# Two heads of a pair in one step: row tiles, a shared ring of banks, and masks split between TensorE and GpSimd

## The chip, the cores and the metric

The kernel runs on one core of a Trainium2 chip. The metric is the device time of one execution in microseconds. Three executions of the kernel before took 3,007.46 to 3,008.17 us, median 3,007.95.

## What is computed

A pre-norm transformer block on x of shape 8 x 1024 x 256, in float32: causal attention with 16 heads of 16, then a feed-forward layer whose tokens are routed to 2 of 8 experts.

```python
x = x + attn(layernorm(x), qkv_w, qkv_b, out_w, out_b)
x = x + ffn(layernorm(x), router_scale, router_w, gating_w, linear_w, per_expert_scale)

# attn, for 8 sequences of 1024 tokens
qkv = (x @ qkv_w + qkv_b).reshape(b, s, 3, h, hd)
q, k, v = (qkv[:, :, 0], qkv[:, :, 1], qkv[:, :, 2])
logits = jnp.einsum('bqhd,bkhd->bhqk', q, k)
logits = jnp.where(causal_mask, -jnp.inf, logits) * scale
att = jax.nn.softmax(logits, axis=-1)
out = jnp.einsum('bhqk,bkhd->bqhd', att, v).reshape(b, s, d)
return out @ out_w + out_b
```

## The kernel before

The program has two parts. The first runs attention and the router, sequence by sequence; the second is a loop over 136 tiles of 128 routed rows through the experts. The order on each engine is written out by hand, and engines meet only at counting semaphores.

**Slots.** A sequence has 8 pairs of heads, so there are 64 slots (`s`, or `g` over all). In slot `g` the second pass of pair `g` runs beside the first pass of pair `g + 1`. A slot has 16 units `u`: key tile `kt = u // 2`, head `j = u % 2`.

**Operands.** GpSimd splits q and k in a high and a low half (`build_qk`, L409) and lays them in `Qa` and `Ka`: 48 rows of products and 2 rows for the maximum, padded to 64 per head, two heads in 128 rows. TensorE turns them (`round_`, L1088), and ScalarE and VectorE copy the turned banks to `QT`, `QTm` and `KT`. `QT` and `QTm` hold one tensor per head, with the other head's 64 rows at zero, so that a matmul over all 128 rows gives one head's scores.

**First pass.** `scores` (L1095) makes queries x keys into one of three banks `S1`. On a diagonal piece a second matmul, of the identity and the bf16 mask `mask_qk`, adds -1e30 above the diagonal (L1105). VectorE takes the maximum of each piece (`reduce_piece`, L687). The maxima go, negated, into two rows of `Qa` (`maxima_to_rows`), which is turned again.

**Second pass.** `shifted` (L1108) makes keys x queries less the maximum into three banks `S2`, again with an identity matmul on diagonal pieces (L1125, `mask_kq`). ScalarE takes exponentials into `probs` (L534). `values` (L1128) multiplies with V, which has a column of ones, in tiles of 32 output rows: tile `2 * h + j` for half `h` of the queries and head `j`, all in one bank `OB`, 12 groups of (`kt`, `h`) per slot. Each float32 matmul here is two instructions. ScalarE copies `OB`, TensorE turns it into `TB`, and VectorE divides (`normalise`).

**Beside.** Slots 1 to 4 also project two token tiles each for the next sequence and two of the output projection for the last. Slot 0 turns the last attention output, slot 6 the normalised rows and router logits, and slot 7 the ranks. VectorE does the norms and the routing between its reductions. GpSimd builds and scatters rows.

Banks: `S1` three, `S2` three, `TB` and `OB` one each.

## Time and profile before

| what | us |
|---|---|
| median of three runs | 3,007.95 |
| span of the profiled execution | 3,004.7 |
| TensorE busy in it | 2,843.1 (95%) |
| VectorE busy | 1,567.4 (52%) |
| ScalarE busy | 1,186.8 (39%) |
| GpSimd busy | 605.1 (20%) |

The profile is one execution. Busy time says how long an engine had an instruction in hand, and ends of matmuls are modelled, so two matmuls that follow at 0.3 us may each be listed with 0.47. The distance between two starts is the firmer measure. PE is TensorE, PEld its weight loads, DVE VectorE, ACT ScalarE, POOL GpSimd. "S" stands for the banks `S1` and `S2` together, since buffer numbers are left out.

### The profile page before, as it was taken

Reading aid. Unit: us, or ns where it says so; the run is one execution under the profiler, and the core shown is the slowest. Engines: PE = TensorE matmul, PEld = TensorE weight load, DVE = VectorE, ACT = ScalarE, POOL = GpSimd, SP = SyncE. Lnnn points to the kernel's source line nnn. Section 1 sums busy time; section 2 is a strip of 40 time slices with the busy share of each in tenths; the row PEclk is TensorE's granted clock in tenths of the full one; section 3 lists DMA queues with packets and bytes.
Section 4 is the critical chain, followed back from the end, with each engine's and each line's share of the span. In section 5 each row is a group of like instructions: output and inputs, shape, how many; then the busy total and the mean of one; then the engine's idle time right before and its main releaser. Section 6 shows DMA issues by size and latency. Waiting matters only on the chain. (4 is left out here: it accounts for less than half of the span.)

```text
span 3004.7 us, 51442 instructions
## 1 busy us (share of the span) xinstructions
PE 2843.1 (95%) x14432; PEld 1634.1 (54%) x14433; DVE 1567.4 (52%) x3986; ACT 1186.8 (39%) x2498; POOL 605.1 (20%) x818
## 2 busy tenths in 40 slices
PE   5999999999999999999999999998299999999994
PEld 3555555555555555555555555555166666666663
DVE  5666666666766676666667666665312122222211
ACT  0545544444544454444454454544022222222221
POOL 1101111221131121022112112212222222222221
PEclk8999999999999999999999999998599999999997
DMA  1000001000000100000010001003322222222224
GB/s 53 8 8 1 1 8 36 9 22 22 22 22 17 36 14 24 15 23 29 8 36 16 22 29 50 16 21 108 125 41 45 45 45 46 46 46 46 44 45 134
DMA packets 77762, 104.02 MB, mean 35 GB/s; under 512 B 7968, under 2 KB 72352, under 8 KB 76896
## 3 DMA queue, kind: packets, MB, share of 16 engines
q0 software_dynamic: 25824, 35.01, 6.9%
q1 hardware_dynamic: 51632, 62.04, 6.7%
q10 hardware_dynamic: 80, 4.19, 0.4%
q8 instruction: 113, 1.85, 0.3%
q14 instruction: 113, 0.93, 0.1%
HBM read 56.78 MB, written 52.83 MB: 36 GB/s over the span
## 5 line engine op out<-in xcount | busy, mean ns | idle before, releaser
L687 DVE TENSOR_REDUCE maxima<-S 128x1 f32<-128x512 f32 (+3 forms) x1536 | 802.2, 553 | 343.8 <-PE S L1105 197.5
L534 ACT ACTIVATE shared<-S 128x512 f32<-128x512 f32 (+3 forms) x1536 | 695.1, 490 | 554.0 <-PE S L1125 538.3
L1139 PE MATMUL OB<-shared,V 128*32 128x512 f32 (+3 forms) x3072 | 644.6, 500 | 0.0
L1122 PE MATMUL S<-QTm,KT 128*128 128x512 f32 (+3 forms) x1536 | 601.5, 432 | 7.9 <-issue 7.7
L1102 PE MATMUL S<-KT,QT 128*128 128x512 f32 (+3 forms) x1536 | 555.9, 400 | 18.2 <-DVE maxima L687 12.7
L1416 PE MATMUL S<-shared,xT 128*128 x1088 | 514.7, 596 | 1.2 <-DVE work L1373 0.7
L1102 PEld LDWEIGHTS S<-KT,QT 128*128 128x128 f32 x1536 | 297.7, 194 | 271.2 <-DVE maxima L687 208.8
L414 POOL CAST Qa<-shared 128x256 fp32r (+1 forms) x128 | 47.7, 400 | 1603.9 <-PE S L1092 1558.5
L1122 PEld LDWEIGHTS S<-QTm,KT 128*128 128x128 f32 x1536 | 301.3, 197 | 126.4 <-ACT shared L534 93.7
L1373 DVE TENSOR_TENSOR work<-work,S 128x512 f32<-128x512 f32 x136 | 93.5, 687 | 469.9 <-PE S L1416 469.9
L1318 POOL DMA_INDIRECT sums<-rows x136 | 211.3, 1554 | 598.2 <-DVE rows L1380 571.6
L1416 PEld LDWEIGHTS S<-shared,xT 128*128 128x128 f32 x1088 | 197.0, 191 | 141.3 <-issue 134.5
L525 ACT ACTIVATE QT<-TB 64x512 fp32r<-64x512 f32 x254 | 150.4, 592 | 308.3 <-PE TB L1092 306.8
L1346 ACT ACTIVATE work<-OB 128x512 f32<-128x512 f32 x136 | 81.3, 598 | 475.4 <-PE OB L1424 475.4
L1433 PE MATMUL S<-shared,work 128*128 x1088 | 257.6, 380 | 1.3 <-ACT work L1346 0.8
L1125 PE MATMUL S<-mask_kq,identb 128*128 128x128 bf16 x1024 | 237.6, 232 | 0.0
L1105 PE MATMUL S<-mask_qk,identb 128*128 128x128 bf16 x1024 | 234.2, 231 | 0.0
L1433 PEld LDWEIGHTS S<-shared,work 128*128 128x128 f32 x1088 | 196.2, 190 | 23.3 <-issue 2.3
L1059 PE MATMUL S<-shared,xT 128*128 128x512 f32 (+1 forms) x512 | 196.5, 510 | 9.1 <-DVE shared L673 6.4
L1380 DVE TENSOR_SCALAR rows<-S,rows 128x256 f32<-128x256 f32 x136 | 65.8, 484 | 189.6 <-PE S L1433 185.4
L1105 PEld LDWEIGHTS S<-mask_qk,identb 128*128 128x128 bf16 x1024 | 98.5, 96 | 115.8 <-issue 72.9
L1139 PEld LDWEIGHTS OB<-shared,V 128*32 128x32 f32 x3072 | 110.3, 108 | 92.4 <-issue 38.7
(170 smaller groups left out, 2567.7 us busy)
## 6 DMA issues: line engine op xcount, KB each, us to landing
rows<-routed SPq DMA_DIRECT2D x136, 129.0 KB, 2.0
shared<-x SPq DMA_DIRECT2D x8, 1024.0 KB, 5.6
sums<-shared SPq DMA_DIRECT2D x8, 1024.0 KB, 4.5
xin<-x SPq DMA_DIRECT2D x15, 512.0 KB, 4.0
shared<-gate_w SPq DMA_DIRECT2D x2, 2048.0 KB, 8.6
shared<-linear_w SPq DMA_DIRECT2D x4, 1024.0 KB, 6.1
shared<-gate_w SPq DMA_DIRECT2D x1, 3072.0 KB, 9.7
sums<-rows POOLq DMA_INDIRECT x136, 3.8
```

What stands on the lines that cost most here:

```text
L525: last = act.activation(dst[j][r, half * 512:(half + 1) * 512], bank[r, :], ACT.Copy)
L534: act.activation(probs[:, u % 4, lo:hi], S2[n % 3][:, lo % 512:(hi - 1) % 512 + 1], ACT.Exp, scale=float(HD) ** -0.5).then_inc(s_e, 1)
L687: dve.tensor_reduce(maxima[:, j, qt, piece:piece + 1], bank[:, 0:n], AX.X, ALU.max).then_inc(s_s1r, 1)
L1059: last = pe.matmul(bank[:, 0:hi - lo], xT[:, c, t % 2], wqkv[:, c, lo:hi], start=(c == 0), stop=(c == DC - 1))
L1102: last = pe.matmul(bank[:, 0:n], QT[par][j][:, qt * P:(qt + 1) * P], KT[par][:, lo:lo + n], start=True, stop=not diagonal)
L1105: last = pe.matmul(bank[:, n - P:n], identb[:], mask_qk[:], start=False, stop=True)
L1122: last = pe.matmul(bank[:, at:end], KT[par][:, kt * P:(kt + 1) * P], QTm[par][j][:, lo:hi], start=True, stop=not diagonal)
L1125: last = pe.matmul(bank[:, at:at + P], identb[:], mask_kq[:], start=False, stop=True)
L1139: last = pe.matmul(OB[q:q + 32, lo - h * 512:512], V[par][:, kt, j], probs[:, (2 * kt + j) % 4, lo:hi], start=(kt == 0), stop=(kt == HALF ...
L1318: pool.indirect_dma_start(sums[:, :], bass.IndirectOffsetOnAxis(ap=xe[:, r, D:D + 1].bitcast(I32), axis=0), ye[:, r, 0:D], None, compute_o ...
L1416: last = pe.matmul(gate_banks[r % 2][n][:, 0:HID], xT[:, c, r % 2], w, start=(c == 0), stop=(c == DC - 1))
L1433: last = pe.matmul(S1[r % 2][:, 0:D], actT[:, r % 2, c * P:(c + 1) * P], w, start=(c == 0), stop=(c == HC - 1))
```

## The change

A slot now has 12 steps of **both** heads. A step is one piece of the first pass (`MAX_PIECES`) or of the second (`EXP_PIECES`), at most 512 columns for each head.

- A step's two matmuls take 48 (first pass) or 50 (second) rows each, from partition 0 and from partition 64, as row tiles of 64 x 128. They write the two banks of a double bank. The zero-padded copies per head go, and `QT`, `QTm` and `KT` hold both heads.
- One VectorE reduction or one ScalarE exponential reads both banks.
- Six banks form three double banks `RING`. Every use of them, scores, turns, projections and router alike, takes the next one in a fixed order, and waits for the reader of the third use back. Turned queries and maxima are one copy of 1024 columns. ScalarE makes all turned copies, of keys too.
- The first pass keeps its causal mask as identity matmuls (`later_key`), two per diagonal step, over all 128 rows. The second pass drops it: GpSimd sets the diagonal block of `probs` to zero after the exponential, eight selects per slot, and `values` waits for them.
- `values` takes both query halves of a key tile at once. The query tiles are dealt to the halves as (0, 3, 4, 7) and (1, 2, 5, 6). `OB` has two banks, `probs` three buffers.
- A token tile's projection is one use of 768 columns with one bias addition. Output projections go two tiles at a time.
- In the expert loop banks are renamed only.

```diff
+        probs.append(sb("probs", [P, 2, S]))
...
-        S2 = [pb(f"S2_{i}", 512) for i in range(3)]
-        S1 = [pb(f"S1_{i}", 512) for i in range(3)]
-        TB = pb("TB", 512)
-        OB = pb("OB", 512)
+        RING = [pb(f"ring{i}", 1024) for i in range(3)]
+        OB = [pb(f"OB{i}", 512) for i in range(2)]
...
+        MAX_PIECES = [(qt, 0) for qt in (7, 6, 5, 4)] + [(qt, 1) for qt in (7, 6, 5, 4)] + [(qt, 0) for qt in (3, 2, 1, 0)]
+        EXP_PIECES = [(kt, h) for kt in range(NT) for h in range(kt // HALF, 2)]
+        SCORED_BY = (2, 4, 5, 6, 8, 9, 11, 12, 12, 12, 12, 12)
+        VALUES_AT = {0: 6, 1: 7, 3: 0, 5: 1, 7: 2, 9: 3, 10: 4, 11: 5}
+        HALVES = ((0, 3, 4, 7), (1, 2, 5, 6))
+        OUTPUT_AT, QUERIES_AT, KEYS_AT, SHIFTED_AT = 3, 6, (9, 11), 10
...
+                def mask(b, flags, s, kt):
+                    hold(s_act, Use(b, flags, s, "exp", EXP_PIECES.index((kt, kt // HALF))).taken)
+                    diagonal = probs[kt % 3][:, :, kt * P:(kt + 1) * P]
+                    pool.affine_select(out=diagonal, in_=diagonal, compare_op=ALU.is_ge, fill=0.0, base=0,
+                                       pattern=[[0, 2], [1, P]], channel_multiplier=-1).then_inc(s_mask, 1)
...
+                    act.activation(probs[kt % 3][:, :, lo:hi], scores_pair(use.bank, hi - lo),
+                                   ACT.Exp, scale=float(HD) ** -0.5).then_inc(s_act, 1)
...
-                dve.tensor_reduce(maxima[:, j, qt, piece:piece + 1], bank[:, 0:n], AX.X,
-                                  ALU.max).then_inc(s_s1r, 1)
+                scores = scores_pair(use.bank, n)
+                dve.wait_ge(s_filled, use.filled)
+                dve.tensor_reduce(maxima[:, :, qt, piece], scores, AX.X, ALU.max).then_inc(s_dve, 1)
...
-                    last = pe.matmul(bank[:, 0:n], QT[par][j][:, qt * P:(qt + 1) * P], KT[par][:, lo:lo + n],
-                                     start=True, stop=not diagonal)
-                    if diagonal:
-                        last = pe.matmul(bank[:, n - P:n], identb[:], mask_qk[:], start=False, stop=True)
+                    pe.wait_ge(use.free_sem, use.free)
+                    for j in range(2):
+                        r = slice(j * ROWS, j * ROWS + PRODUCTS)
+                        last = pe.matmul(use.bank[:, j * 512:j * 512 + n], QT[par][r, qt * P:(qt + 1) * P],
+                                         KT[par][r, lo:hi], start=True, stop=not diagonal)
+                    for j in range(2 if diagonal else 0):
+                        last = pe.matmul(use.bank[:, j * 512 + n - P:j * 512 + n], identb[:], later_key[:],
+                                         start=False, stop=True)
+                    last.then_inc(s_filled, 1)
...
+                    for j in range(2):
+                        r = slice(j * ROWS, j * ROWS + SCORED)
+                        last = pe.matmul(use.bank[:, j * 512:j * 512 + hi - lo], KT[par][r, kt * P:(kt + 1) * P],
+                                         QTm[par][r, lo:hi], start=True, stop=True)
...
-                        if diagonal:
-                            last = pe.matmul(bank[:, at:at + P], identb[:], mask_kq[:], start=False, stop=True)
...
+                    pe.wait_ge(s_mask, g * NT + kt + 1)
...
+                            for j in range(2):
+                                q = 32 * (2 * half + j)
+                                tiles = pick(probs[kt % 3][:, j].rearrange("p (t n) -> p t n", n=P))
+                                last = pe.matmul(OB[par][q:q + 32, first * P:end * P], V[par][:, kt, j], tiles,
+                                                 start=(kt == 0), stop=(kt == (7, 6)[half]))
```

How TensorE's instructions stand early in a slot. Before, inside unit 3, with the first value groups of key tile 0 (S1, S2: banks; 32x512: 32 output rows, 512 columns):

```order
L1122 MATMUL S2_1<-QTm0_1,KT0 128x512
L1102 MATMUL S1_2<-KT1,QT1_0 128x384
L1105 MATMUL S1_2<-mask_qk,identb 128x128
L1139 MATMUL OB<-shared,V0 32x512 x2
L1102 MATMUL S1_0<-KT1,QT1_1 128x512
L1139 MATMUL OB<-shared,V0 32x512 x2
L1102 MATMUL S1_1<-KT1,QT1_1 128x384
L1105 MATMUL S1_1<-mask_qk,identb 128x128
L1122 MATMUL S2_2<-QTm0_0,KT0 128x256
L1125 MATMUL S2_2<-mask_kq,identb 128x128
```

After, steps 2 and 3, up to the value group of key tile 0 (ring: double banks; OB0: output bank; in brackets the semaphores that the instruction waits for, by engine that reads the ring):

```order
L1159 MATMUL ring0<-KT1,QT1 128x512 [waits ring_read_by_vector,ring_read_by_scalar]
L1159 MATMUL ring0<-KT1,QT1 128x512
L1162 MATMUL ring0<-later_key,identb 128x128 x2
L1173 MATMUL ring1<-QTm0,KT0 128x384 [waits ring_read_by_vector]
L1173 MATMUL ring1<-QTm0,KT0 128x384
L1159 MATMUL ring2<-KT1,QT1 128x384 [waits ring_read_by_scalar]
L1159 MATMUL ring2<-KT1,QT1 128x384
L1162 MATMUL ring2<-later_key,identb 128x128 x2
L1173 MATMUL ring0<-QTm0,KT0 128x512 [waits ring_read_by_vector]
L1173 MATMUL ring0<-QTm0,KT0 128x512
L1211 MATMUL OB0<-shared,V0 32x512 [waits o_copied,v_built,probs_masked,ring_read_by_scalar]
L1211 MATMUL OB0<-shared,V0 32x512 x3
```

Each head's score of a piece was a matmul of its own with its own mask and bank. Now two stand together in one ring bank, masks follow only in the first pass, the value group is one of both halves, and what wants a bank waits for the reader of the third use back.

ScalarE, which empties the banks of the second pass, late in a slot. Before, from the copies of the second half of a later pair's turned queries (QT0, 64 rows per head) to those of the next pair's turned queries with maxima (QTm1; the other head's rows are VectorE's):

```order
L525 ACTIVATE QT0_0<-TB 64x512
L525 ACTIVATE QT0_1<-TB 64x512
L534 ACTIVATE shared<-S2_0 128x384
L534 ACTIVATE shared<-S2_1 128x384
L534 ACTIVATE shared<-S2_2 128x256
L525 ACTIVATE QTm1_0<-TB 64x512
L534 ACTIVATE shared<-S2_0 128x256
L534 ACTIVATE shared<-S2_1 128x128
L525 ACTIVATE QTm1_0<-S1_0 64x512
```

After, from the turned queries (QT1, 1024 columns) to the end of the slot, where keys (KT1) and maxima (QTm0) are copied too:

```order
L604 ACTIVATE QT1<-ring1 128x1024
L617 ACTIVATE shared<-ring0 128x2x512
L617 ACTIVATE shared<-ring1 128x2x512
L617 ACTIVATE probs<-ring2 128x2x384
L608 ACTIVATE KT1<-ring0 128x512
L617 ACTIVATE shared<-ring1 128x2x256
L604 ACTIVATE QTm0<-ring2 128x1024
L617 ACTIVATE shared<-ring0 128x2x128
L608 ACTIVATE KT1<-ring1 128x512
```

The copies of 64 rows x 512 became copies of 128 x 1024, the keys' copies came over from VectorE, and all of them read ring banks in turn with the exponentials.

## Rows read from the trace of the kernel before

**Rows 1.** The page: engines' busy time, and TensorE's busy tenths in forty slices.
```profile
PE 2843.1 (95%) x14432; PEld 1634.1 (54%) x14433; DVE 1567.4 (52%) x3986; ACT 1186.8 (39%) x2498; POOL 605.1 (20%) x818
...
PE   5999999999999999999999999998299999999994
```

**Rows 2.** Windows: stretch, length, each engine's busy us (instructions), clock, DMA share, GB/s.
```profile
1061.00:1317.20 256.20, 252.04 (x1432) 140.01 (x1431) 172.56 (x461) 123.14 (x261) 48.55 (x83) 0.99 0.07 22
1120.60:1154.60 34.00, 34.00 (x187) 18.96 (x186) 21.31 (x48) 15.21 (x32) 7.26 (x13) 1.00 0.05 16
1256.70:1283.10 26.40, 26.40 (x159) 14.02 (x158) 20.14 (x56) 14.58 (x31) 3.30 (x9) 1.00 0.21 61
2170.00:2965.00 795.00, 793.58 (x2982) 489.21 (x2982) 158.77 (x271) 200.22 (x408) 208.20 (x134) 1.00 0.29 44
```

**Rows 3.** Timeline, TensorE, a plain slot: start us, us, engine, line, operation, operands.
```profile
1256.67 0.48 PE L1122 MATMUL S<-QTm,KT 128*128 128x512 f32 x1
1256.98 0.40 PE L1102 MATMUL S<-KT,QT 128*128 128x512 f32 x1
1257.22 0.23 PE L1105 MATMUL S<-mask_qk,identb 128*128 128x128 bf16 x1
1257.26 0.47 PE L1102 MATMUL S<-KT,QT 128*128 128x512 f32 x1
...
1258.29 0.23 PE L1105 MATMUL S<-mask_qk,identb 128*128 128x128 bf16 x1
1258.45 1.05 PE L1139 MATMUL OB<-shared,V 128*32 128x512 f32 x4
1259.43 0.50 PE L1102 MATMUL S<-KT,QT 128*128 128x512 f32 x1
...
1261.12 0.23 PE L1105 MATMUL S<-mask_qk,identb 128*128 128x128 bf16 x1
...
1263.00 0.84 PE L1139 MATMUL OB<-shared,V 128*32 128x384 f32 x4
1263.77 0.38 PE L1102 MATMUL S<-KT,QT 128*128 128x256 f32 x1
...
1268.98 0.66 PE L1092 MATMUL TB<-ident,Qa 128*128 128x128 f32 x4
1269.39 0.47 PE L1122 MATMUL S<-QTm,KT 128*128 128x512 f32 x1
```

**Rows 4.** Timeline, TensorE, the last slot, where two value groups stand together.
```profile
2078.66 1.07 PE L1139 MATMUL OB<-shared,V 128*32 128x128 f32 x8
2079.66 0.43 PE L1081 MATMUL S<-r_chosen,not_before 128*128 128x64 f32 x2
```

**Rows 5.** The page's costliest groups: count, then busy us and mean ns.
```profile
L1122 PE MATMUL S<-QTm,KT 128*128 128x512 f32 (+3 forms) x1536 | 601.5, 432 | 7.9 <-issue 7.7
...
L1102 PEld LDWEIGHTS S<-KT,QT 128*128 128x128 f32 x1536 | 297.7, 194 | 271.2 <-DVE maxima L687 208.8
```

**Rows 6.** Groups by form, VectorE: the first pass's maxima.
```profile
L687 DVE TENSOR_REDUCE maxima<-S 128x1 f32<-128x512 f32 x768 | 510.9, 686 | 235.0 <-PE S L1102 133.1 <-PE S L1105 95.4 <-DVE r_count L804 1.3
...
L687 DVE TENSOR_REDUCE maxima<-S 128x1 f32<-128x128 f32 x256 | 68.1, 285 | 9.2 <-PE S L1105 7.3 <-DVEq L679 0.3
```

**Rows 7.** Groups by form, ScalarE: the exponentials.
```profile
L534 ACT ACTIVATE shared<-S 128x512 f32<-128x512 f32 x768 | 441.9, 600 | 99.2 <-PE S L1125 94.8
...
L534 ACT ACTIVATE shared<-S 128x128 f32<-128x128 f32 x256 | 69.6, 272 | 202.4 <-PE S L1125 202.0
```

**Rows 8.** Timeline, VectorE, the same plain slot.
```profile
1261.39 0.56 DVE L687 TENSOR_REDUCE maxima<-S 128x1 f32<-128x384 f32 x1 [0.35 <-PE S L1105]
```

**Rows 9.** Waits in the plain slot: us in total, times, longest.
```profile
PEld S L1102 <- DVE maxima L687: 3.8, 6, 0.8
```

**Rows 10.** Groups by form, GpSimd: a select at the start.
```profile
L374 POOL TENSOR_SCALAR_AFFINE_SELECT mask_kq<-mask_kq 128x128 bf16<-128x128 bf16 x1 | 0.3, 292 | 0.1
```

**Rows 11.** Windows: a stretch behind the last slot (columns as in rows 2).
```profile
2086.50:2097.00 10.50, 7.08 (x22) 5.03 (x23) 1.01 (x4) 2.39 (x4) 7.89 (x9) 0.53 0.86 298
```

More of the change, by code:

```diff
@@ new lines, in preln_attention_then_routed_ffn @@
+        first = [use for m in range(HALF) for use in (("xturn", m), ("qkv", 2 * m), ("qkv", 2 * m + 1))]
+        first += [("kt", 0), ("kt", 1), ("qt", 0)] + [("max", c) for c in range(STEPS)]
+        first += [("qm", 0), ("qt", 1), ("kt", 2), ("kt", 3)]
+        FIRST, FIRST_COUNTS, end = count_uses(
+            [(place - len(first) + 33, use, True) for place, use in enumerate(first)], ENDING)
+        assert [(e, n - FIRST_COUNTS[e]) for e, n in end] == ENDING and len(first) <= 33
+        final = [("o", 0)] + [(name, m) for name in ("aturn", "add", "hturn") for m in range(HALF)]
@@ L458, in sequence, with scatter @@
-                def sequence(b, before, behind, routed_before):
-                    for s in range(PAIRS):
-                        slot(b, s, before, behind)
-                        if s < NT // 2 and routed_before:
-                            if s == 0:
+                def scatter(t, k):
+                    pool.indirect_dma_start(
+                        routed[:, :], bass.IndirectOffsetOnAxis(ap=slot_index[k][:, t:t + 1], axis=0),
+                        rows[k][:, t, :], None).then_inc(s_scat, 16)
@@ L1050, in turn_h @@
-                def turn_h(b, m):
-                    turn(lambda r: rows[0][:, 2 * m + r, 0:D], s_hturn, s_hcopy, b * HALF + m)
-                def project(b, t, i, position, bank):
-                    lo, hi = QKV_HALVES[i]
-                    pe.wait_ge(s_xcopy, 1 + b * HALF + t // 2 + 1)
-                    pe.wait_ge(s_s1r, position + 1)
-                    for c in range(DC):
-                        last = pe.matmul(bank[:, 0:hi - lo], xT[:, c, t % 2], wqkv[:, c, lo:hi],
-                                         start=(c == 0), stop=(c == DC - 1))
-                    last.then_inc(s_qkvp, 1)
@@ new lines, in turn_attn, with turn_h, project @@
+                def turn_attn(use, m):
+                    turn(use, lambda r: attn[:, PLACE[2 * m + r]])
+                def turn_h(use, m):
+                    turn(use, lambda r: rows[0][:, 2 * m + r, 0:D])
+                def project(use, t):
+                    if not use.untouched:
+                        pe.wait_ge(use.free_sem, use.free)
+                    for lo, hi in ((0, 512), (512, 3 * D)):
+                        for c in range(DC):
+                            last = pe.matmul(use.bank[:, lo:hi], xT[:, c, t % 2], wqkv[:, c, lo:hi],
+                                             start=(c == 0), stop=(c == DC - 1))
+                    last.then_inc(s_filled, 1)
@@ new lines, in project_out, with router_logits @@
+                def project_out(use, m):
+                    pe.wait_ge(use.free_sem, use.free)
+                    for r in range(2):
+                        t = 2 * m + r
+                        for c in range(DC):
+                            last = pe.matmul(use.bank[:, r * D:(r + 1) * D], turned_all[:, c, t * P:(t + 1) * P],
+                                             wout[:, c], start=(c == 0), stop=(c == DC - 1))
+                    last.then_inc(s_filled, 1)
+                def router_logits(use):
+                    pe.wait_ge(use.free_sem, use.free)
@@ L1128, in values, with turn_rows @@
-                def values(g, par, kt, h):
-                    pe.wait_ge(s_e, 3 + g * NP + parts_before(2 * kt + 2))
-                    if kt == 0 and h == 0:
+                              start=True, stop=True).then_inc(s_filled, 1)
+                def turn_rows(use, src, first, tiles):
+                    pe.wait_ge(use.free_sem, use.free)
+                    for i in range(tiles):
+                        tile = src[:, first + i].rearrange("p j r -> p (j r)").bitcast(F32)
+                        last = pe.transpose(use.bank[:, i * P:(i + 1) * P], tile, ident[:])
+                    last.then_inc(s_filled, 1)
@@ new lines, in values @@
+                    for n in range(2):
+                        for half in range(2):
+                            runs = query_runs(half, kt)
+                            if n >= len(runs):
+                                continue
+                            first, end, pick = runs[n]
+                            for j in range(2):
[3 more added lines that the diff above has]
+                                                 start=(kt == 0), stop=(kt == (7, 6)[half]))
@@ L1180, in sequence @@
                 def sequence(b, before, behind):
+                    flags = before, behind
                     for s in range(PAIRS):
```

1086 lines of the change are left out of this document (552 added, 534 removed).

## The prediction

> **What bounds the kernel now.** I read the page's shares and its forty slices first [rows 1], then stretches of the trace as windows [rows 2]. TensorE is busy for 95% of the span, at nine tenths and more in nearly every slice, and in the stretches below at 0.99 to 1.00 of full clock. The attention blocks take about the first 2,070 us: 8 sequences of 8 "slots", a slot being one pair of heads. Eight slots of a middle sequence take 256.2 us, and in them TensorE is busy 252.0, VectorE 172.6, ScalarE 123.1. A slot with little beside it takes 26.4 us, and TensorE is busy for all of it. The expert loop behind (795 us shown) is also TensorE's, and the change only renames its banks, so I take it as unchanged. The question is therefore what a slot costs on TensorE, and what waits appear once TensorE has less to do.
>
> Since the ends of matmuls are modelled, I price by the distance from start to start in the timeline of that plain slot [rows 3]. A 512-column score costs 0.31 us (1256.67 to 1256.98) or 0.24 (1256.98 to 1257.22), and a mask behind it 0.04 (1257.22 to 1257.26). A group of value matmuls, which sit in 32-column tiles, costs 0.98 us at 512 columns (1258.45 to 1259.43) and 0.77 at 384 (1263.00 to 1263.77); by the same step of 0.21 that is 0.56 and 0.35 at 256 and 128. The mask ahead of such a group costs 0.16 instead of 0.04 (1258.29 to 1258.45), so entering another tile shape costs 0.12. A transpose costs 0.41 / 4 = 0.10.
>
> **The change, part by part, for one plain slot of 26.4 us.** Counts are from the code.
>
> *Values.* Before, 12 groups per slot: six of 512 columns, two each of 384, 256 and 128, that is 6 x 0.98 + 2 x (0.77 + 0.56 + 0.35) = 9.2 us, plus 12 x 0.12 = 1.4 for entering. After, both halves of the queries go into one group of four column tiles, the tiles dealt out so that the longer half has 512, 512, 384, 384, 256, 256, 128, 128 columns: 2 x (0.98 + 0.77 + 0.56 + 0.35) = 5.3, plus 8 x 0.12 = 1.0. That four tiles run side by side is in the trace: where two groups already stand in a row, 8 matmuls of 128 and 512 columns take 1.00 us together [rows 4], against 0.35 + 0.98 in sequence. Saved: 10.6 - 6.3 = 4.3 us.
>
> *Scores and masks.* What is left of the slot is 26.4 - 10.6 for values - 28 transposes at 0.10-0.11 (3.0) = 12.8 us, for 48 score matmuls and 32 masks (24 scores per pass, 1536 / 64 [rows 5], and by the code 16 masks per pass), or 0.27 per score with its masks. After, the two heads of a step are two matmuls on rows 0 to 63 and 64 to 127 of the array, into two banks. If they run side by side, 24 pairs cost what 24 matmuls did: 24 x 0.27 = 6.5, and the 16 masks of the first pass stay at about 0.05 = 0.8. The 16 masks of the second go to GpSimd. Saved: 12.8 - 7.3 = 5.5 us. No row shows two row tiles side by side. The bounds are 0.24 per pair (0.7 us less per slot) and two full matmuls per pair (6.5 us more). I take the first kind, since the nearest row, the column tiles [rows 4], shows independent parts of the array overlapping.
>
> *Changes of tile shape.* Scores become 64-row tiles, while masks, transposes and projections stay whole. In a plain slot 8 diagonal steps go to a whole-array mask and back (16 changes), and the turning of queries, keys, maxima and output adds 6, so 22 that weren't there. At 0.12 each, the nearest row, that is 2.6 us. The bounds are 0 (a whole-array matmul may join without emptying the array) and 0.24 (the next weights can't be loaded ahead either, about another 0.12). TensorE's own work is then 26.4 - 4.3 - 5.5 + 2.6 = 19.2 us.
>
> The Trainium skill, "TensorEngine Tiling (Array Packing)", Tiling Modes (Key Properties), says that changing the tiling mode drains TensorE, which speaks against keeping the masks on it: by that rule all 22 changes cost the 0.12 that the trace shows for the value groups. This case's trace agrees for column tiles and shows nothing for row tiles.
>
> *Readers and ring.* Before, second-pass scores, first-pass scores and turns had banks of their own. Now three double banks serve all 29 uses of a plain slot in strict order, so use n waits until use n-3 is read. VectorE's read of 512 columns takes 0.686 us and of 128 0.285 [rows 6], so 1.045 ns per column and 0.15 fixed; a pair of 512 takes 1.22, and the 12 of a slot 9216 x 1.045 ns + 12 x 0.15 = 11.4. ScalarE: 0.600 and 0.272 [rows 7], so 0.854 ns per column and 0.163 fixed, 9.8 us per slot for the exponentials, and it takes over the copies of turned keys and maxima from VectorE (1.2 and 1.0 us). From 20.1 busy VectorE falls to about 16, and ScalarE stays near 14.5: neither fills 19.2 us. But the first five steps hold eight of the twelve first-pass reads: 4 x 1.22 + 1.22 + 0.95 + 0.69 + 0.42 = 8.2, the normalisation of the last pair in the middle, 0.8, and a lap from freed bank to read. That lap is 0.05 to the matmul, its 0.24, masks, and 0.27 from the mask's start to the read (1261.12 to 1261.39 [rows 3, 8]), about 0.7, and it is bare where the output's turn stands in the ring: 9.0 + 2 x 0.6 = 10.2 us. TensorE's own work there is 13 pairs (3.5), three value groups (1.7), output (0.4), 8 masks (0.4) and 12 changes (1.4) = 7.4. So 2.8 us of waiting appear. Later in the slot the reads are shorter and TensorE has more to do between them, so I add none there. Today the waits are short: in the plain slot 3.8 us of weight loads wait for VectorE while matmuls run [rows 9]. Slot after: 19.2 + 2.8 = 22.0 us.
>
> *GpSimd.* It gets 8 selects of 2 x 128 columns per slot, between exponential and values. One of 128 columns took 0.292 us [rows 10], so about 0.5 each, 4 us on an engine busy for 3.3 of 26.4 us. Value groups stand two steps behind their exponential (3 us or more), so I price this at nothing. Where a build or a DMA issue stands ahead of a select the cover thins, which is a rival.
>
> **Sum.** 64 x (26.4 - 22.0) = 282 us off the profiled 3,004.7: 2,723. Slots with projections (34.0 us) carry the same 7.6 us extra. It hides part of the waiting, and VectorE's small links add to it elsewhere; I let these cancel. The median of the runs stands 3.3 above the profile's span, which I add to it and to every time below, so **2,726 us**.
>
> **Rivals.**
> (B) Changes between row tiles and whole array cost nothing: own work 16.6 us, waits 2.8, slot 19.4, 64 x 7.0 = 448 off, **2,560 us**. For it: transposes and scores follow each other today without loss. Against: the value groups.
> (C) The two row tiles don't overlap. TensorE gets 6.5 us more, of which 1.5 fill waits: slot 27.0, 64 x 0.6 = 38 over today, **3,046 us, slower**. It decides once a pair costs over about 0.45 us. Nothing in the trace speaks for it.
> (D) The clock. Where TensorE waits often, at the end of attention, it was busy 7.1 of 10.5 us and was granted 0.53 of full speed [rows 11], about its lower level of 1.2 GHz. If waits brought that for a third of each slot, the 16.6 us of streaming would grow by 5.5 and the slot to 27.5: **3,078 us, slower**. Against: the expected busy share is 19.2 / 22.0 = 87%, in gaps of about 1 us.
> (E) GpSimd's mask comes late behind its builds and DMA issues, so values wait, and ScalarE behind them for a free buffer: 2 us per slot, **2,854 us**.
> (F) The weight loads of a pair go one behind the other: 2 x 0.194 = 0.39 us [rows 5] against a step of 0.31, 0.08 more, 24 x 0.08 = 2 us per slot, **2,854 us**.
> The Trainium skill, "TensorE: Matmul & The Clock Gate", Part 3 (Measured speedup vs the span model), gives 3.07 times for four row tiles and not four; as an estimate from that page a pair would cost 1.3 times a single matmul, 24 x 0.27 x 0.3 = 1.9 us per slot. No run here shows it.
>
> **How the numbers follow.** Forecast 0.52, B 0.22, E 0.09, F 0.09, C 0.05, D 0.03. The forecast's own bounds (changes at 0 or 0.24, waits at 1 or 4 us per slot) give 2,560 and 2,890 by the changes alone, 2,610 and 2,800 by the waits alone, 2,450 and 2,970 by both together. The range of 2,520 to 2,880 holds the forecast with nearly all of one bound at its end, B, E and F, and leaves out C and D. Differences under 0.2% (6 us) can't be told from none. Faster 0.92, same 0.01, slower 0.07.
>
> **What would show it.** Pairs: the two score matmuls of a step start within 0.02 us, and the next step 0.24 to 0.31 later. Changes: score start to mask start exceeds 0.24 and mask to next score 0.04, by about 0.12 each. Values: a group of 512 stays at 0.98. Ring: new TensorE idle time behind VectorE's reductions, over 1 us per slot, gathered in the first five steps, and none behind GpSimd. Clock: 0.97 or more through the slices of attention. The forecast falls if pairs run in sequence, if a slot's TensorE waits exceed 4 us, or if the clock drops.

## The result, and the profile after

The changed kernel takes 3,067.65 us (median of four runs, 3,064.48 to 3,073.05) against 3,008.06 before (four executions too): 1.020 times as long, 95% interval 1.0185 to 1.0214. The forecast was 2,726 us, range 2,520 to 2,880. It was wrong, and on the other side.

The page of the profiled execution (span 3,067.4 us) has TensorE's busy time, its tenths in forty slices and the granted clock in tenths:

```profile
PE 2789.4 (91%) x15200; PEld 1518.4 (50%) x15201; DVE 1273.4 (42%) x2666; ACT 1100.4 (36%) x1602; POOL 816.3 (27%) x1344
...
PE   6999999899999989999998999998389999999994
...
PEclk8796877788678678867877886776699999999997
```

Against [rows 1], VectorE's busy time falls by 294 us. TensorE's falls by 54 only, where the forecast takes 64 x (26.4 - 19.2) = 461 of work from it. The third row is the surprise: the clock stands at six to nine tenths through attention. Before, attention stood at 0.99 to 1.00 [rows 2]. The mean over the span is 0.822, and it was 0.971.

The same in windows (columns as in [rows 2]): eight slots of a middle sequence, a slot without projections (the plain slot of the forecast), two slots of the last sequence that follow each other with nearly the same work, and slot 6 of two other sequences.

```profile
1127.10:1396.73 269.63, 250.34 (x1531) 128.56 (x1527) 137.11 (x296) 112.51 (x149) 75.11 (x148) 0.76 0.06 21
1298.19:1328.87 30.68, 28.82 (x172) 13.93 (x168) 16.38 (x37) 13.17 (x17) 6.39 (x15) 0.61 0.17 53
1962.59:1988.74 26.15, 24.11 (x181) 12.45 (x177) 13.70 (x21) 13.20 (x17) 10.33 (x19) 0.89 0.06 21
1988.74:2020.35 31.61, 30.60 (x180) 15.45 (x177) 13.89 (x21) 13.14 (x17) 10.31 (x19) 0.66 0.05 18
824.43:858.94 34.51, 31.23 (x179) 15.63 (x175) 19.62 (x48) 13.28 (x17) 7.77 (x17) 0.60 0.01 3
1369.12:1396.77 27.65, 24.25 (x179) 12.21 (x175) 19.53 (x48) 13.13 (x17) 7.77 (x17) 0.81 0.02 4
```

The plain slot takes 30.68 us where it took 26.4, at a clock of 0.61, which is TensorE at its lower level (1.2 GHz) for 2 x 0.39 = 78% of it. The last four rows price that. The second slot of the last sequence takes 5.46 us more than the first with no more work, and has 2 x 0.34 x 31.61 = 21.5 us at the lower level where the first has 2 x 0.11 x 26.15 = 5.8. So a microsecond at the lower level costs 5.46 / 15.7 = 0.35 us. The pair of slots 6 gives 6.86 / 17.1 = 0.40 in the same way, and the run with full rows below gives 126 us for 417 us less at the lower level, 0.30. Over the span, the lower level takes 2 x 0.178 x 3,067.4 = 1,092 us after and 2 x 0.029 x 3,004.7 = 174 before, and 918 x 0.35 = 320 us (275 to 370 by the other two prices). **With the clock of before the changed kernel would take about 2,750 us**, by an estimate that leaves 2,700 to 2,790 open. The forecast lies inside, but no run shows that time.

What stands around a fall of the clock, inside the plain slot (windows):

```profile
1300.00:1314.00 14.00, 14.00 (x82) 7.20 (x80) 7.91 (x22) 5.51 (x7) 2.46 (x6) 0.50 0.03 4
1320.00:1322.00 2.00, 1.17 (x12) 0.57 (x14) 1.97 (x4) 1.02 (x1) 0.31 (x1) 1.00 0.03 8
1322.00:1324.00 2.00, 1.10 (x10) 0.42 (x6) 1.84 (x4) 1.02 (x1) 0.84 (x3) 0.65 0.00 0
1324.00:1326.00 2.00, 1.99 (x10) 0.77 (x10) 1.97 (x4) 0.41 (x1) 0.00 (x0) 0.50 0.01 4
```

The clock falls behind 4 us in which TensorE is busy for a little over half. But in the 14 us of the first row it stays at 0.50 although TensorE is busy throughout. (In between it came back to 1.00.) So waits are near the fall, and busy time alone does not bring the clock back.

The waits are where they were expected and small. TensorE's matmuls waiting, from 110 to 2,070 us (us in total, times, longest), and two of these waits in the first steps of a slot, from the timeline:

```profile
PE ring L1159 <- DVE maxima L767: 79.4, 159, 1.8
...
PE ring L1147 <- DVE maxima L767: 18.2, 35, 1.0
PE ring L1173 <- DVE maxima L767: 16.7, 31, 1.3
```

```profile
1321.69 0.50 PE L1159 MATMUL ring<-KT,QT 48*128 48x512 f32 x2 [0.63 <-DVE maxima L767]
1323.72 0.79 PE L1159 MATMUL ring<-KT,QT 48*128 48x512 f32 x2 [0.90 <-DVE maxima L767]
```

That is 114 us, or 1.8 per slot. All of TensorE's idle time in the eight slots is 269.63 - 250.34 = 19.3 us, 2.4 per slot. Three groups of the page answer the remaining questions: VectorE's reduction of both heads, the GpSimd select, and the kept masks.

```profile
L767 DVE TENSOR_REDUCE maxima<-ring 128x2 f32<-128x1024 f32 (+3 forms) x768 | 710.6, 954 | 553.2 <-PE ring L1159 318.2
...
L504 POOL TENSOR_SCALAR_AFFINE_SELECT shared<-shared 128x256 f32<-128x256 f32 x384 | 159.7, 416 | 1184.0 <-ACT shared L617 1174.8
...
L1162 PE MATMUL ring<-later_key,identb 128*128 128x128 bf16 x1024 | 178.5, 269 | 0.0
```

VectorE's twelve reductions of a slot take 0.954 us on average, where the prediction had 11.4 / 12 = 0.95. A select takes 0.416 us, where it had about 0.5. The 1,024 masks are 16 per slot, all of the first pass. What one costs is read below from the distance between starts, since its listed 0.269 is modelled.

### The profile page after: what moved, and what is told of

It is laid out like the page before. It is cut to its first block and busy times, and to the rows that moved or that the text cites. A ratio compares the mean times of both kernels' runs of the same rounds, so it can differ in the third digit from the quotient of the medians.

```text
span 3067.4 us, 49352 instructions
## 1 busy us (share of the span) xinstructions
PE 2789.4 (91%) x15200; PEld 1518.4 (50%) x15201; DVE 1273.4 (42%) x2666; ACT 1100.4 (36%) x1602; POOL 816.3 (27%) x1344
## 5 line engine op out<-in xcount | busy, mean ns | idle before, releaser
L767 DVE TENSOR_REDUCE maxima<-ring 128x2 f32<-128x1024 f32 (+3 forms) x768 | 710.6, 954 | 553.2 <-PE ring L1159 318.2
L617 ACT ACTIVATE shared<-ring 128x1024 f32<-128x1024 f32 (+3 forms) x576 | 466.3, 810 | 616.1 <-PE ring L1173 537.9
L1471 PE MATMUL ring<-shared,xT 128*128 x1088 | 513.4, 594 | 1.2 <-DVE work L1428 0.7
L1159 PE MATMUL ring<-KT,QT 48*128 48x512 f32 (+3 forms) x1536 | 381.0, 506 | 102.6 <-DVE maxima L767 87.2
L1173 PE MATMUL ring<-QTm,KT 50*128 50x512 f32 (+3 forms) x1536 | 405.3, 529 | 33.5 <-DVE maxima L767 17.5
L1211 PE MATMUL OB<-shared,V 128*32 128x256 f32 (+2 forms) x3328 | 398.7, 534 | 0.2 <-ACT shared L617 0.2
L1471 PEld LDWEIGHTS ring<-shared,xT 128*128 128x128 f32 x1088 | 196.6, 191 | 140.5 <-issue 133.6
L1488 PE MATMUL ring<-shared,work 128*128 x1088 | 257.6, 380 | 1.3 <-ACT work L1401 0.8
L1488 PEld LDWEIGHTS ring<-shared,work 128*128 128x128 f32 x1088 | 196.2, 190 | 23.3 <-issue 2.2
L1109 PE MATMUL ring<-shared,xT 128*128 128x512 f32 (+1 forms) x512 | 196.5, 530 | 2.7 <-ACT xT L592 2.7
L1109 PEld LDWEIGHTS ring<-shared,xT 128*128 128x128 f32 x512 | 99.3, 204 | 100.3 <-issue 81.1
```

Source lines behind the costliest of these rows:

```text
L617: act.activation(probs[kt % 3][:, :, lo:hi], scores_pair(use.bank, hi - lo), ACT.Exp, scale=float(HD) ** -0.5).then_inc(s_act, 1)
L767: dve.tensor_reduce(maxima[:, :, qt, piece], scores, AX.X, ALU.max).then_inc(s_dve, 1)
L1109: last = pe.matmul(use.bank[:, lo:hi], xT[:, c, t % 2], wqkv[:, c, lo:hi], start=(c == 0), stop=(c == DC - 1))
L1159: last = pe.matmul(use.bank[:, j * 512:j * 512 + n], QT[par][r, qt * P:(qt + 1) * P], KT[par][r, lo:hi], start=True, stop=not diagonal)
L1173: last = pe.matmul(use.bank[:, j * 512:j * 512 + hi - lo], KT[par][r, kt * P:(kt + 1) * P], QTm[par][r, lo:hi], start=True, stop=True)
L1211: last = pe.matmul(OB[par][q:q + 32, first * P:end * P], V[par][:, kt, j], tiles, start=(kt == 0), stop=(kt == (7, 6)[half]))
```

## The experiments

Two theories stand behind the expectations, and a null:

- **G**: the clock falls where TensorE waits about 1 us for VectorE, so the waits cost far more than their length.
- **S**: it falls because the array has too little to do. In the first four runs S put this to the changes of tile shape, whatever the waits; from the fifth on, to how many of the array's rows and columns take part over time. In this second form a wait counts too, since nothing takes part in it.
- **N**: the clock hangs on neither.

Each ratio is to the kernel before as timed beside the run (3,003.6 to 3,008.2 us). The half reads and the run without masks leave out part of the work, so their results are not those of the kernel.

| kernel | median us | ratio to before | clock |
|---|---|---|---|
| before | 3,008 | 1 | 0.971 |
| changed | 3,067.7 | 1.020 | 0.822 |
| half reads by VectorE | 2,718.4 | 0.905 | 0.915 |
| no first-pass masks | 2,982.1 | 0.993 | 0.828 |
| masks as 64-row tiles | 2,931.6 | 0.975 | 0.860 |
| first-pass pieces spread | 3,058.1 | 1.016 | 0.829 |
| before, value halves joined | 2,902.2 | 0.966 | 0.966 |
| five whole-array fillers | 2,875.0 | 0.957 | 0.920 |
| five row-tile fillers | 3,044.3 | 1.012 | 0.846 |
| full rows | 2,941.4 | 0.980 | 0.885 |
| before, scores on 64 rows | 3,625.9 | one run | 0.900 |
| full rows, fillers | 2,827.8 | 0.941 | 0.941 |
| and masks as 64-row tiles | 2,793.2 | 0.930 | 0.945 |
| and more fillers | 2,765.9 | 0.9205 | 0.969 |

### Half reads: take the waits away

```diff
-                scores = scores_pair(use.bank, n)
+                scores = scores_pair(use.bank, n // 2)
```

> The changed kernel, but VectorE's twelve reductions per slot read only half of each head's columns (the other half is left out of the maximum), so a 512-pair read takes about 0.69 us instead of 1.22. TensorE's work is untouched. In the changed kernel the clock fell to half for 960 of the 2,049 us between the first and the last output turn. Theory G (gap): it falls because TensorE waits for VectorE in the first steps of each slot, about 1 us in one stretch. Then the half-clock time shrinks below 300 us, the mean clock rises to 0.93 or more, and the time is about 2,780 us (plain slot about 24). Theory S (streaming): it falls because paired and emptied tiles stream too few columns per microsecond, waits or not. Then the mean clock stays under 0.87 and the time above 2,950 us.

Measured 2,718.4 us, ratio 0.9052 (0.9032 to 0.9071), clock 0.915. Same matmuls, 349 us less. G is nearer than the first form of S, whose clock stays low, though the clock is short of G's 0.93 and the time below its 2,780. The waits take 114 us in all, so most of the gain is clock: the time at the lower level falls from 1,092 to 2 x 0.085 x 2,721.2 = 463 us. So fewer waits do raise the clock of this kernel. The second form of S has room for that, as the same matmuls stand in less time. The run also gives TensorE's own work at full clock, in the plain slot as a window and as the timeline of its matmuls (columns as in [rows 2] and [rows 3]; x2 is one pair):

```profile
1091.54:1111.68 20.14, 19.50 (x172) 10.23 (x168) 11.82 (x37) 12.80 (x18) 6.35 (x16) 1.00 0.25 80
```

```profile
1093.69 0.50 PE L1159 MATMUL ring<-KT,QT 48*128 48x512 f32 x2 [0.18 <-DVE maxima L767]
1094.13 0.28 PE L1162 MATMUL ring<-later_key,identb 128*128 128x128 bf16 x2
1094.35 0.51 PE L1173 MATMUL ring<-QTm,KT 50*128 50x512 f32 x2
1094.78 1.07 PE L1211 MATMUL OB<-shared,V 128*32 128x256 f32 x12
1095.78 0.44 PE L1159 MATMUL ring<-KT,QT 48*128 48x384 f32 x2
...
1109.40 0.45 PE L1173 MATMUL ring<-QTm,KT 50*128 50x384 f32 x2
1109.69 0.35 PE L1159 MATMUL ring<-KT,QT 48*128 48x384 f32 x2
```

Busy 19.50 us; the forecast had 19.2. A pair of 384 columns is followed by the next pair after 0.29 us (1109.40 to 1109.69), so the two row tiles of a pair run side by side. A pair of 512 ahead of another tile shape takes 0.43 to 0.44, which is 0.19 over the 0.24 of [rows 3], or 0.12 over its 0.31. Two masks and the way back take 0.22, which is 0.14 over 2 x 0.04. The first value group takes 1.00.

### No masks, masks as row tiles, pieces spread

No first-pass masks at all:

```diff
-                    for j in range(2 if diagonal else 0):
-                        last = pe.matmul(use.bank[:, j * 512 + n - P:j * 512 + n], identb[:], later_key[:],
-                                         start=False, stop=True)
```

> The changed kernel with the first pass's causal masks left out (16 identity matmuls per slot, and 16 changes between row tiles and the whole array). At full clock this takes about 8 x (0.07 + 0.15 + 0.2) = 3.4 us of TensorE time out of a slot. Theory G: the waits for VectorE at the slot's start stay or grow, so the clock stays at 0.80 to 0.84 and the time falls by about 64 x 3.4 to 2,850 us. Theory S: with fewer drains the array streams more columns per microsecond, the mean clock rises to 0.90 or more, and the time falls to about 2,720 us.

Measured 2,982.1 us, 0.993 (0.991 to 0.995), clock 0.828. The clock is as G said, but the time fell by 86 us where 218 was expected. The same waits of TensorE's as above:

```profile
PE ring L1159 <- DVE maxima L767: 81.5, 155, 1.8
PE ring L1170 <- DVE maxima L767: 53.4, 108, 1.6
PE ring L1147 <- DVE maxima L767: 38.2, 55, 1.4
```

173 us, 59 more than in the changed kernel: beside VectorE's reads, freed TensorE time turns into waiting. So the masks' price does not simply add up here, and with less work for TensorE the clock does not rise, where the first form of S had 0.90 or more.

Masks as row tiles on the head's own 64 rows, two per head, each adding half of the mask's 128 rows of output:

```diff
-                    for j in range(2 if diagonal else 0):
-                        last = pe.matmul(use.bank[:, j * 512 + n - P:j * 512 + n], identb[:], later_key[:],
-                                         start=False, stop=True)
+                    for k in range(2 if diagonal else 0):
+                        for j in range(2):
+                            r = slice(j * ROWS, (j + 1) * ROWS)
+                            last = pe.matmul(use.bank[:, j * 512 + n - P:j * 512 + n], pick_rows[k][r, :],
+                                             later_key[k][r, :], start=False, stop=k == 1)
```

> The changed kernel with the first pass's masks as row tiles: for each head two 64-row matmuls of 128 columns, each adding the mask on half of the output rows, so the tile shape does not change between score and mask. The mask work stays (two concurrent pairs per diagonal step, about 0.11 to 0.2 us), the 16 changes of shape per slot go. Theory G: the clock stays at 0.80 to 0.85, and the time falls by 64 x (2.5 to 3) us to about 2,890. Theory S: clock 0.88 or more, time about 2,780 us. If changes of shape cost nothing, the time stays within 20 us of 3,067.

Measured 2,931.6 us, 0.9753 (0.9734 to 0.9772), clock 0.860: above G's 0.80 to 0.85, below S's 0.88, and slower than both times named. The kernel gains 136 us. The time at the lower level falls from 1,092 to 2 x 0.140 x 2,933.7 = 821 us, so by the price of 0.35 some 95 of the 136 are clock. With the masks' work kept in the array the clock is higher than without masks. The timeline at full clock also prices the change of shape:

```profile
1065.04 0.45 PE L1165 MATMUL ring<-KT,QT 48*128 48x384 f32 x2
1065.33 0.29 PE L1170 MATMUL ring<-later_key,pick_rows 64*128 64x128 bf16 x4
1065.42 0.37 PE L1165 MATMUL ring<-KT,QT 48*128 48x256 f32 x2
```

Pair and masks take 0.38 us here, and 0.37 + 0.22 = 0.59 with whole-array masks behind the same pair (from 1095.78 to 1096.37 in the half-read run). Two changes less are 0.21 us less, or 0.10 for one, if the mask's work itself costs the same in both forms.

First-pass pieces spread over more steps:

```diff
-        SCORED_BY = (2, 4, 5, 6, 8, 9, 11, 12, 12, 12, 12, 12)
+        SCORED_BY = (1, 2, 4, 5, 6, 7, 9, 10, 12, 12, 12, 12)
```

> The changed kernel with the twelve first-pass pieces spread over nine steps, (1, 2, 4, 5, 6, 7, 9, 10, 12) done by step instead of (2, 4, 5, 6, 8, 9, 11, 12). Same instructions in another order. Theory G: fewer VectorE reads stand in a row at the slot's start, the 1 us waits there shrink, the clock rises to 0.88 or more and the time falls below 2,980 us. Theory S: the clock stays within 0.02 of 0.82 and the time within 40 us of 3,067.

Measured 3,058.1 us, 1.016 (1.0119 to 1.020), clock 0.829, S's numbers. The largest waits:

```profile
PE ring L1159 <- DVE maxima L767: 73.1, 113, 1.9
PE ring L1173 <- DVE maxima L767: 37.4, 102, 1.1
```

Their sum of 110 against 96 for the same two lines of the changed kernel shows that the waits only moved. This run decides nothing.

### The values alone, in the kernel before

```diff
-                                if halves:
-                                    values(g, par, u // 2 - 1, halves.pop(0))
```

The two value groups of a key tile then stand in one row.

> The kernel before with one edit: the two value groups of a key tile stand together, so up to eight value matmuls run in four column tiles side by side. Banks, zero-padded operands, masks and readers stay as before. By the rows of before a plain slot saves the overlap of the two groups (for key tiles 0 to 3 the shorter of 0.98 and 0.98, 0.77, 0.56, 0.35 us, together 2.7) and four entries at 0.12 (0.5): 3.2 us, 64 x 3.2 = 200 us. Gap theory (G: the clock falls where TensorE waits about 1 us for VectorE): VectorE is busy for 20 of the 23 us that are left, TensorE begins to wait for it, and the mean clock falls from 0.971 to below 0.93: 2,860 to 2,960 us. Work theory (S: it falls where the streamed matmuls fill few rows and columns of the array): each stretch of other work stays full-array, value tiles get denser, so the clock stays at 0.96 or more: about 2,810 us.

Measured 2,902.2 us, 0.9658 (0.9642 to 0.9674), clock 0.966. Its plain slot as a window, then two value groups and a wait in its timeline:

```profile
1194.24:1218.76 24.52, 23.80 (x158) 13.43 (x156) 19.91 (x56) 14.57 (x33) 3.27 (x9) 1.00 0.20 61
```

```profile
1197.36 1.04 PE L1102 MATMUL S<-KT,QT 128*128 128x512 f32 x2 [0.62 <-DVE maxima L687]
...
1198.40 1.07 PE L1139 MATMUL OB<-shared,V 128*32 128x512 f32 x8
1199.40 0.39 PE L1122 MATMUL S<-QTm,KT 128*128 128x256 f32 x1
```

Eight value matmuls take 1.00 us, as four did, so the price of the values holds. The slot fell by 1.9 us, not 3.2: VectorE is busy for 19.9 of 24.5 us, and TensorE now waits for it. Those waits (0.7 us per slot) did not lower the clock. That is the first evidence against G, in a kernel whose scores use the whole array, but a weak one, since the changed kernel has more of them (1.8). S had the clock right and the time, 2,810 us, wrong; the time lies in G's range, but with a clock that G had below 0.93.

### Fillers: the same time, more or less of the array

Five unread matmuls of 512 columns per slot, ahead of the waits of first-pass steps 1 to 5, first over the whole array, then on 48 rows:

```diff
+                                if 1 <= c <= 5:
...
+                                    pe.matmul(OB[par][0:P, :], QT[1 - par][0:P, 0:P],
+                                              KT[1 - par][0:P, 0:512], start=True, stop=True)
```

> The changed kernel with five matmuls more in each slot, one ahead of the wait of each of the first-pass steps 1 to 5: whole array, 128 rows by 128 columns of weights, 512 columns, into the output bank that is not in use; nothing reads them. They add 5 x 0.24 = 1.2 us of TensorE work per slot (77 us in all) where it waits 1 to 2.6 us for VectorE. G: the waits are filled, the mean clock goes from 0.822 to 0.92 or more and the time falls although the work grows: 2,780 to 2,900 us. S: the same sign, since the whole array works, so this run alone doesn't tell them apart. Null theory (N: the clock does not hang on these waits): clock within 0.02 of 0.822, time 3,070 to 3,160 us.

> The same five matmuls in the same places, but as one row tile each: 48 rows of the array instead of 128, so 3/8 of the work in the array in the same time, and no change of tile shape against the scores around them. G: as good as the whole-array filler or better (no changes of shape): clock within 0.02 of that run, 2,750 to 2,880 us. S: the array's work hardly grows, clock below 0.87, time above 2,980 us. N: clock within 0.02 of 0.822, 3,070 to 3,160 us.

Whole array: 2,875.0 us, 0.9568 (0.9546 to 0.9589), clock 0.920. **Work added, 193 us less than the changed kernel.** On 48 rows: 3,044.3 us, 1.0121 (1.0085 to 1.0156), clock 0.846, as S said. N had 0.822 within 0.02 for both and is out. The waits of the whole-array run and of the 48-row run:

```profile
PE ring L1147 <- DVE maxima L767: 20.7, 45, 0.6
PE ring L1159 <- DVE maxima L767: 18.6, 26, 1.2
...
PE ring L1173 <- DVE maxima L767: 13.3, 53, 0.4
```

```profile
PE ring L1159 <- DVE maxima L767: 38.4, 83, 1.3
PE ring L1173 <- DVE maxima L767: 33.4, 80, 0.8
PE ring L1147 <- DVE maxima L767: 19.4, 41, 0.6
```

One doubt remains: 53 us of waits against 91, since a whole-array filler also changes the tile shape and takes longer. The next run has no such doubt.

### Full rows: the same matmuls, more rows

```diff
-                        r = slice(j * ROWS, j * ROWS + PRODUCTS)
+                        r = slice(j * ROWS, (j + 1) * ROWS)
...
-                        r = slice(j * ROWS, j * ROWS + SCORED)
+                        r = slice(j * ROWS, (j + 1) * ROWS)
```

> The changed kernel, whose score matmuls now take all 64 rows of their row tile instead of 48 and 50. The rows added hold zeros in the queries' operand, so the scores are the same, and as many matmuls of as many columns run at the same places; GpSimd clears the two rows of maxima once more per slot (one small fill). Only the rows of the array that take part in a pair of scores grow, from 96 and 100 to 128. S (the clock hangs on how much of the array works): mean clock from 0.822 to 0.86 or more, time 2,880 to 3,010 us. G (it hangs on the waits for VectorE alone) and N (neither): nothing is changed in the waits, clock within 0.015 of 0.822, time within 20 us of 3,068.

Measured 2,941.4 us, 0.9797 (0.9781 to 0.9814), clock 0.885: 126 us off the changed kernel for multiplying by zeros. Eight slots of a middle sequence, and TensorE's waits:

```profile
1064.99:1320.91 255.92, 231.43 (x1531) 119.34 (x1527) 137.69 (x296) 111.59 (x149) 75.39 (x156) 0.84 0.07 22
```

```profile
PE ring L1163 <- DVE maxima L771: 90.7, 171, 1.8
PE ring L1177 <- DVE maxima L771: 39.5, 82, 1.3
PE ring L1151 <- DVE maxima L771: 21.4, 48, 0.6
```

And a pair of 384 columns with its mask, at full clock:

```profile
1810.03 0.44 PE L1163 MATMUL ring<-KT,QT 64*128 64x384 f32 x2
1810.40 0.29 PE L1166 MATMUL ring<-later_key,identb 128*128 128x128 bf16 x2
```

The pair takes 0.37 us up to its mask, as it did on 48 rows (1095.78 to 1096.15 in the half-read run), so at full clock the rows added cost no time. GpSimd also clears the maxima's two rows once per slot. There are as many matmuls as in the changed kernel (x1531), but the clock is 0.84 instead of 0.76 and the stretch 13.7 us shorter. TensorE waits for 152 us instead of 114, and is busy for 90% of the stretch instead of 93%. G alone and N have no place for that; S has.

### Scores on 64 rows, in the kernel before

```diff
-                    last = pe.matmul(bank[:, 0:n], QT[par][j][:, qt * P:(qt + 1) * P], KT[par][:, lo:lo + n],
+                    rows_of = slice(j * ROWS, (j + 1) * ROWS)
+                    last = pe.matmul(bank[:, 0:n], QT[par][j][rows_of, qt * P:(qt + 1) * P], KT[par][rows_of, lo:lo + n],
```

The second pass has the same edit.

> The kernel before, with each score matmul on its own head's 64 rows instead of all 128 (the rows left out hold zeros in the queries' operand, so the scores are the same). Half of the array works in a score, and masks, transposes and values stay as they are. TensorE gets up to 80 changes of tile shape per slot more, so it never waits for VectorE; at 0.1 to 0.2 us each the time goes to 3,400 to 3,900 us at full clock. S: the mean clock falls from 0.971 to below 0.90 though no wait for VectorE is left. G: TensorE has no waits, so the clock stays at 0.96 or more.

3,625.9 us, clock 0.900. Three slots, the first with projections, the second plain, the third at the end of a sequence:

```profile
1530.28:1571.25 40.97, 40.97 (x186) 19.69 (x185) 21.69 (x49) 15.61 (x33) 7.18 (x13) 1.00 0.04 14
1956.67:1990.87 34.20, 34.20 (x158) 15.59 (x157) 20.77 (x57) 15.09 (x32) 3.23 (x9) 0.95 0.14 47
2035.65:2089.75 54.10, 54.10 (x164) 22.97 (x163) 22.08 (x64) 15.34 (x31) 2.45 (x7) 0.54 0.01 2
```

TensorE is busy for every microsecond of the third slot, and its clock is 0.54. So the clock falls without any wait in that slot. But in slots with projections, whose matmuls are whole-array, it stays at 1.00, and the mean came out at 0.90, not below it. The fall is in the right direction and smaller than S named. The time isn't an argument, since it holds the changes of shape. They also leave the array with less to do, so this single run doesn't tell thin scores from changes of shape; it only shows that waits are not needed for a low clock.

### Together

Full rows and the five whole-array fillers; then the masks as 64-row tiles too:

> The changed kernel with both edits that add work in the array: all 64 rows of each row tile, and the five whole-array matmuls ahead of the waits of the first-pass steps 1 to 5. S: the two add up: clock 0.94 or more, time 2,780 to 2,850 us. G: the rows do nothing, so it is as the whole-array filler alone: clock within 0.015 of 0.920, time within 20 us of 2,875.

> As the run with full rows and filler, and the first-pass masks as 64-row tiles too (each of 128 rows of output in two pieces of 64), which spares the 16 changes of tile shape around them. At full clock the masks as tiles are worth about what they were in the changed kernel, 136 us less the share of the clock: 1 to 2 us per slot. S: more of the slot is waiting and less is whole-array work, so the clock is 0.01 to 0.03 below the run before it; time 2,700 to 2,800 us, the fastest of all. G: clock 0.90 or more, the same time.

2,827.8 us, 0.9412 (0.9397 to 0.9428), clock 0.941; and 2,793.2 us, 0.9299 (0.9283 to 0.9314), clock 0.945. Rows add to fillers, as S says and G does not. With tiled masks S named a clock 0.01 to 0.03 lower, and it came out 0.004 higher: a miss. The tiled masks give 35 us here and 136 at the low clock.

In the last, the slots where the clock still fell get more fillers:

```diff
+                                    for _ in range(3 if s in (0, 7) else 2 if s == 6 else 1):
```

> The fastest kernel so far (full rows, filler, masks as 64-row tiles: 2,793 us, clock 0.945) with more whole-array matmuls in the slots around the end of a sequence, where its clock still falls: three ahead of each of the five waits in the last and the first slot, two in the last but one, 25 per sequence more, 25 x 8 x 0.24 = 48 us of work. S: half of it fills waits and the clock goes to 0.96 or more, which gives back some 60 us: 2,740 to 2,795 us. G and N: the waits there are short, so the work adds 20 to 48 us at a clock within 0.005 of 0.945.

2,765.9 us, 0.9205 (0.9186 to 0.9224), clock 0.969. This is the fastest kernel that does the whole work, 8% under the kernel before, with 505 matmuls that nobody reads (16,729 matmuls on its page, 16,224 on that of the tiled masks alone). The clock is S's, and G's and N's 0.945 is missed. Its clock row, eight slots, and the plain slot:

```profile
PEclk8999999999999999999999999985999999999997
```

```profile
1354.09:1376.96 22.87, 21.32 (x199) 11.42 (x195) 16.61 (x37) 12.91 (x18) 6.44 (x16) 1.00 0.22 71
973.77:1205.55 231.78, 215.68 (x1723) 119.68 (x1720) 138.59 (x296) 111.50 (x150) 75.13 (x157) 0.98 0.08 24
```

231.78 us stand against 256.20 before [rows 2] and 269.63 in the changed kernel.

## Why the prediction was wrong, by its own steps

**The clock (rival D, given 0.03) failed.** "Clock: 0.97 or more through the slices of attention" was the forecast's condition, and it was 0.6 to 0.9. The forecast put the clock's cost at nothing, and it is about 320 us. D's price of 3,078 us is close to the 3,068 measured, and that is luck. D let waits bring the lower level for a third of each slot, at 5.5 us; measured are 2 x 0.24 = 48% of the eight slots, at an estimated 320 / 64 = 5.0. And waits are only part of the cause. I argued from a busy share of 87% that the clock would hold. The share came out at 93%, with the slower clock in it, and the clock fell all the same. Full rows raised the clock while waits grew, and the kernel before with thin scores had a clock of 0.54 at 100% busy. Shorter reads, which take waits away, raised it as well. What I didn't see is what the change takes out of the array. By the prediction's own prices it cuts scores, masks and values from 23.4 to 13.6 us per slot, a pair has 96 or 100 rows at work where each of its two matmuls had 128, and half of the whole-array masks go; waits, turns and changes of shape take up the rest of the slot. That the kernel before kept its clock through its padding fits the run with its scores on 64 rows, which has the changes of shape in it too, so it is not shown by itself.

The Trainium skill, "TensorE: Matmul & The Clock Gate", Part 1 (The HAM clock gate), says that a monitor of PE's activity passes the full clock or half of it, by how busy PE was recently. The trace agrees on the two levels: 1.00 and 0.50 in the short windows above, and 0.65 where the clock changes. But "busy" is not the profile's busy time: with full rows TensorE was busy for less of the stretch and had the higher clock, and there the measurement decides.

**Changes of tile shape**: about right. I took 0.12 each. Against the 0.24 of [rows 3], at full clock it is 0.19 going into a mask and 0.14 coming back, 22 x 0.165 = 3.6 us for 22 changes. Against the same steps with tiled masks it is 0.10, or 2.3 us. The 2.6 us foretold lie between. Rival B (free changes) is out. The rule of the Trainium skill, "TensorEngine Tiling (Array Packing)", Tiling Modes (Key Properties), is that a change of mode drains TensorE. These figures, 0.10 to 0.19 us for a change, agree with it for row tiles too.

**Pairs**: right. Two row tiles cost one step, 0.29 us for 384 columns; C is out, since in C a pair costs over 0.45 without a change of shape behind it. F, with 0.08 more for each pair, isn't seen either: a single matmul of 384 columns takes 0.28 (1260.84 to its mask at 1261.12, from the timeline of [rows 3]). **Values**: right, 1.00 us for a full group, in both kernels. **Own work at full clock**: 19.50 us against 19.2, in the half-read run.

**Waits**: 2.8 us per slot foretold, 1.8 measured by releaser and 2.4 as idle time, gathered in the first steps, behind VectorE's reductions. A slower TensorE waits less: with full rows, at the higher clock, the three rows above come to 152 / 64 = 2.4. The slot's sum of 22.0 us can't be seen in the changed kernel, which has no plain slot at full clock. With five fillers it is 22.99 at full clock:

```profile
1163.00:1185.99 22.99, 21.76 (x178) 11.09 (x174) 16.66 (x37) 12.93 (x18) 6.49 (x16) 1.00 0.21 69
```

(Full rows and fillers, the plain slot as a window.) **GpSimd** (rival E): the select took 0.416 us, 0.5 foretold. No wait of TensorE's matmuls for it is in the changed kernel's list, but the loads of the values' weights waited 33.8 + 4.7 us for it from 110 to 2,070 us. That is at most 0.6 us per slot, where E had 2; E as priced is out.

So each part that a run shows lies near its price, and the clock, which had none, adds about 320 us. The sum of the parts by itself is shown by no run: 2,750 us is the measured time less the estimate for the clock.

## What to carry to other kernels

Before a change thins out TensorE's work (row tiles in place of zero padding, masks moved off, groups side by side), count how many rows and columns of the array stay at work over time, and price the granted clock as a term of its own; the busy share doesn't tell it. If it falls afterwards, try the cheap repairs first: zero rows cost no time here, and a whole-array matmul in a wait that is there anyway can pay for itself (77 us of fillers made the kernel 193 us faster). Masks of a row-tiled score belong in row tiles as well.

## What the runs showed that was not expected

- Zero rows are worth having: pairs on 128 rows instead of 96 and 100, same columns, clock 0.822 to 0.885, 126 us less.
- 315 whole-array matmuls that nobody reads made the kernel 193 us faster; the same number on 48 rows made it 23 us faster.
- TensorE, 100% busy by the profile for 54 us, was granted 0.54 of its clock.
- A microsecond at the lower level cost 0.30 to 0.40 us here. Work that is TensorE's alone would lose 0.5 if it took twice as long there.
- A change between row tiles and the whole array costs 0.10 us at full clock against the same step without it, and up to 0.19 against the kernel before.
- What stays open: how zeros compare with other data in the added rows wasn't tried, nor which of the columns or rows counts more. How much of the fall is due to waits and how much to thin tiles isn't separated: each step alone (half reads 0.915, whole-array fillers 0.920, full rows 0.885) brings the clock back only in part.
